# Weights of the output projection turned by VectorE and DMA, and small reorderings at both ends, in a two-layer conditional attention kernel

**Profiler page.** The page is one execution under the profiler, slowest core; times in us unless marked ns, Lnnn a source line. Parts: engine busy times, 40 slices in busy tenths (PEclk is TensorE's granted clock), DMA queues, the critical chain, the costliest instruction groups (busy, mean ns, idle before and its releaser), DMA issues.

```text
span 444.9 us, 13460 instructions
## 1 busy us (share of the span) xinstructions
PE 432.9 (97%) x5864; PEld 347.7 (78%) x5864; DVE 281.7 (63%) x352; ACT 129.6 (29%) x208; POOL 128.9 (29%) x79
## 2 busy tenths in 40 slices
PE   7999998999999999999999999999999999999997
PEld 5786876888878888788877888788887888888775
DVE  2738974688537865388726886268744687348732
ACT  2327252134132331324112340313313332113300
POOL 2103550165003630056100660027400562006500
PEclk9999999999999999999999999999999999999999
DMA  5994322433413442414224243133330322200242
GB/s 151 324 214 106 84 63 52 105 74 98 119 43 72 93 119 72 99 35 116 101 49 105 64 110 104 32 93 88 103 97 1 90 46 104 50 3 1 72 121 94
DMA packets 39962, 39.69 MB, mean 89 GB/s; under 512 B 9090, under 2 KB 25570, under 8 KB 39906
## 3 DMA queue, kind: packets, MB, share of 16 engines
q1 hardware_dynamic: 39042, 37.92, 32.9%
q10 hardware_dynamic: 672, 0.84, 0.7%
q0 software_dynamic: 192, 0.10, 0.1%
HBM read 13.66 MB, written 8.39 MB: 50 GB/s over the span
## 4 chain that ended last, share of the span: by engine, by line
PE 80%; DVE 8%; SPq 3%; DMA 3%; issue 2%; POOL 2%; ACT 2%; DVEq 0%; POOLq 0%
PE work L786 48%; PE work L827 19%; PE av L872 5%; PE score L855 5%; PE score L749 3%; SPq L225 2%; POOL prob L332 2%; DVE prob L562 2%; DVE rowmax L569 1%; DMA x_sb<-in_x_dram 1%; DVE probT L581 1%; DVE rowsum L573 1%; DMA attnT_h<-V 1%; ACT x L363 1%; DVE V L509 1%
## 5 line engine op out<-in xcount | busy, mean ns | idle before, releaser
L327 POOL TENSOR_TENSOR prob<-prob,rowmax 128x1024 f32<-128x1024 f32 x32 | 60.9, 1905 | 250.0 <-DVE rowmax L569 250.0
L332 POOL TENSOR_TENSOR prob<-prob,rowinv 128x1024 f32<-128x1024 f32 x32 | 62.9, 1965 | 29.1 <-DVE rowinv L575 28.9
L573 DVE TENSOR_REDUCE rowsum<-prob 128x16 f32<-128x1024 f32 x32 | 39.0, 1219 | 21.6 <-ACT prob L406 21.5
L562 DVE TENSOR_TENSOR prob<-score,mask 128x1024 f32<-128x1024 f32 x32 | 38.6, 1210 | 19.0 <-PE score L855 16.7
L786 PE MATMUL work<-wvT_h,x1T_l 128*128 128x512 f32 x124 | 49.4, 398 | 0.9 <-DVE wvT_l L514 0.9
L786 PE MATMUL work<-x1T_h,wqT_l 128*128 128x512 f32 x116 | 47.8, 412 | 1.8 <-DVE QT L554 1.2
L786 PE MATMUL work<-wvT_h,x1T_h 128*128 128x512 f32 x124 | 48.3, 390 | 0.0
L786 PE MATMUL work<-wvT_l,x1T_h 128*128 128x512 f32 x124 | 48.3, 390 | 0.0
L406 ACT ACTIVATE prob<-prob 128x1024 f32<-128x1024 f32 x32 | 33.9, 1058 | 48.9 <-POOL prob L327 48.9
L363 ACT ACTIVATE KT<-work 128x512 f32<-128x512 f32 x30 | 17.9, 598 | 101.1 <-PE work L786 100.5
L786 PE MATMUL work<-x1T_h,wkT_l 128*128 128x512 f32 x120 | 46.9, 391 | 0.0
(11 more groups left out here) (109 smaller groups left out, 665.8 us busy)
## 6 DMA issues: line engine op xcount, KB each, us to landing
probT<-probT SPq DMA_DIRECT2D x64, 128.0 KB, 2.3
out_dram<-x SPq DMA_DIRECT2D x32, 256.0 KB, 2.0
x_sb<-in_x_dram SPq DMA_DIRECT2D x30, 256.0 KB, 4.6
x1T<-turned_x SPq DMA_DIRECT2D x112, 64.0 KB
prob<-in_L_cond_Wk_dram SPq DMA_DIRECT2D x2, 512.0 KB, 7.6
x<-in_L_cond_Wv_dram SPq DMA_DIRECT2D x1, 1024.0 KB, 7.4
x<-in_L_cond_Wo_dram SPq DMA_DIRECT2D x1, 1024.0 KB, 9.1
attnT_h<-V SPq DMA_DIRECT2D x16, 64.0 KB
```

Source lines behind the costliest of these rows:

```text
L327: nc.gpsimd.tensor_tensor(prob[:, c], prob[:, c], broadcast(rowmax, c), ALU.subtract).then_inc(shifted, 1)
L332: nc.gpsimd.tensor_tensor(prob[:, c], prob[:, c], broadcast(rowinv, c), ALU.mult).then_inc(normed, 1)
L562: nc.vector.tensor_tensor(prob[:, c].rearrange("q (r p) k -> q r p k", r=R), score[:, :, n * 256:(n + 1) * 256].rearrange("q r (p k) -> q ...
L573: nc.vector.reduce_sum(rowsum[:, c, :], prob[:, c], AX_X).then_inc(summed, 1)
```

**Starting point.**

| what | before |
| --- | --- |
| time, median of 3 runs (lowest to highest) | 446.88 us (446.27 to 448.02) |
| the profiled execution: its time, and its span | 446.71 us, 444.9 us |
| TensorE busy | 432.9 us, 97% of the span |
| VectorE, ScalarE, GpSimd busy | 281.7, 129.6, 128.9 us |
| granted TensorE clock | full in all slices |
| TensorE busy in 0-5, 5-10, 10-15 us | 3.34, 3.54, 3.81 us |
| TensorE busy in 55-60, 60-65, 65-70 us | 4.65, 4.43, 3.75 us |
| TensorE busy in 425-430, 430-435, 440-445 us | 4.56, 4.42, 1.63 us |
| VectorE busy in 20-25, 25-30, 35-40, 40-45, 45-50, 50-55 us | 2.69, 1.72, 3.83, 5.00, 4.21, 4.91 us |

**Task.**

```python
# x: (64, 64, 512); L0_cond_weights: (200, 64, 64); Wq, Wk, Wv, Wo: (512, 512)
w = L0_cond_weights[itok]
x = x + einsum('bct,bcd->bdt', x, w)
q, k, v = (proj(x, W) for W in (Wq, Wk, Wv))    # 'bsd,ed->bse', 16 heads of 32
q = q * minimum(cond, 4.0)
scores = einsum('bhqd,bhkd->bhqk', q, k) / sqrt(32)
attn = softmax(where(causal, scores, finfo.min))
out = einsum('bhqk,bhkd->bhqd', attn, v)
x = x + einsum('bsd,ed->bse', out, Wo)
```

**Change tried.** wo is no longer transposed by TensorE. It is loaded ahead of the second group's x, VectorE turns it in 32x32 blocks into probT, which is idle so early, sixteen more DMAs of SyncE move the blocks into attnT_h, and ScalarE and VectorE split it into high and low, as for wv; wv's blocks are now moved into x1T. GpSimd's zeroing of a part of probT comes after those moves. ScalarE issues the first four prob moves. The third group's x and parameters are loaded after the x1T moves of group 1 are issued. The first group's eight parameter loads are shared out among the queues in another way. v3 of the first section is copied by VectorE. In the steady sections q0's scaling stands before the turning of the fourth prob chunk. In the last section the first scores stand before k2. The last output tile is made in two column halves, in two PSUM banks, each added and stored by itself. Renamings and semaphore declarations are left out here.

```diff
@@ -34,14 +34,13 @@
     FIRST = {"wq0": 0, "wq1": 1, "q0": 0, "wk0": 3, "q1": 2, "wk1": 1, "k0": 0, "wq2": 3, "k1": 2, "wq3": 1, "q2": 0,
-             "wk2": 3, "q3": 2, "wk3": 1, "k2": 0, "k3": 2, "wo0": 3, "v0": 0, "wo1": 1, "v1": 2, "wo2": 3, "v2": 0,
-             "wo3": 2, "v3": 1}
+             "wk2": 3, "q3": 2, "wk3": 1, "k2": 0, "k3": 2, "v0": 0, "v1": 1, "v2": 2, "v3": 0}
     STEADY = {f: n % 2 for n, f in enumerate("q0 k0 q1 k1 q2 k2 q3 k3 v0 v1 v2 v3 o0 o1 o2 o3".split())}
...
-    W0_SP, W0_ACT, W0_POOL = (0, 1, 4), (2, 3, 5), (6, 7)
+    W0_SP, W0_ACT, W0_POOL = (2, 4), (0, 1, 6), (3, 5, 7)
     W1_SP, W1_POOL = (0, 1, 2, 3), (4, 5, 6, 7)
...
@@ -188,9 +187,17 @@
         attn_done = sem("attn_done")
+        last_full = sem("last_full")
+        last_summed = sem("last_summed")
         y_moved = sem("y_moved")
...
+        def move_prob_on(engine):
+            for b2 in range(2):
+                q0, q1 = b2 * HALF, b2 * HALF + B32
+                engine.dma_start(probT[q0:q0 + B32, :, 2, :], probT[q1:q1 + B32, :, 1, :]).then_inc(probT_moved, 16)
+                engine.dma_start(probT[q0:q0 + B32, :, 0, :], probT[q0:q0 + B32, :, 1, :]).then_inc(probT_moved, 16)
...
@@ -228,20 +238,19 @@
                 sp.wait_ge(x1_turned, g * PAIRS).then_inc(moving, 1)
-                if not (isinstance(g, int) and g == 1):
+                if isinstance(g, int) and g == 1:
+                    sp.wait_ge(w_low["wv"], C)
+                else:
                     sp.wait_ge(x1T_low, g * C)
...
-            def move_wv():
-                sp.wait_ge(wv_turned, C)
-                move_turned(moved_wv, turned_wv, wv_moved)
+            def move_weight(k):
+                sp.wait_ge(w_turned[k], C)
+                move_turned(moved[k], turned_w[k], w_moved[k])
...
                 sp.wait_ge(turned, g * C + 2 * n + 2)
-                for b2 in range(2):
-                    q0, q1 = b2 * HALF, b2 * HALF + B32
-                    sp.dma_start(probT[q0:q0 + B32, :, 2, :], probT[q1:q1 + B32, :, 1, :]).then_inc(probT_moved, 16)
-                    sp.dma_start(probT[q0:q0 + B32, :, 0, :], probT[q0:q0 + B32, :, 1, :]).then_inc(probT_moved, 16)
+                move_prob_on(sp)
...
@@ -259,6 +268,7 @@
             sp.dma_start(raw["wk"][:, 2:4], w_chunks["wk"][:, 2:4]).then_inc(wk_loaded[1], 16)
+            sp.dma_start(raw["wo"], w_chunks["wo"]).then_inc(raw_loaded["wo"], 16)
...
@@ -266,15 +276,13 @@
                     load_w(1, W1_SP, [w_loaded] * GB)
-                    sp.dma_start(raw["wo"], w_chunks["wo"]).then_inc(raw_loaded["wo"], 16)
-                    move_wv()
+                    move_weight("wv")
+                    move_weight("wo")
+                    move_x1T(1)
...
                     load_x(2)
-                    load_w(2, range(1), [w_loaded] * GB)
-                    move_x1T(1)
-                    move_prob(0, 0)
-                    load_w(2, range(1, GB), [w_loaded] * GB)
+                    load_w(2, range(GB), [w_loaded] * GB)
                     return
...
@@ -293,14 +301,17 @@
-            sp.wait_ge(probT_zero, 1)
             section(section_first, 0)
...
             section(section_last, (G - 1) % GENS)
-            for p in range(PAIRS):
+            for p in range(PAIRS - 1):
                 store(epilogue, G - 1, (G - 1) % GENS, p)
-            sp.wait_ge(y_moved, 16 + 16 * PAIRS * G)
+            for half in range(2):
+                cols = slice(half * 256, (half + 1) * 256)
+                sp.wait_ge(last_summed, half + 1)
+                sp.dma_start(out_v[G - 1, 3][:, cols], gens[(G - 1) % GENS][:, 3, cols]).then_inc(y_moved, 16)
+            sp.wait_ge(y_moved, 16 + 16 * PAIRS * G + 16)
...
@@ -317,8 +328,6 @@
-            nc.gpsimd.memset(probT[:, :, 0, :], 0.0).then_inc(probT_zero, 1)
...
@@ -336,6 +345,10 @@
                     shift(g, c + 1)
+                    if isinstance(g, int) and g == 0 and c == 0:
+                        pool.wait_ge(w_moved["wo"], 16 * R * R)
+                        nc.gpsimd.memset(probT[:, :, 0, :], 0.0).then_inc(probT_zero, 1)
                     normalise(g, c)
...
@@ -355,9 +368,11 @@
             act.wait_ge(idx_loaded, 16)
-            for b in W0_ACT:
+            for b in W0_ACT[:2]:
                 load_one_w(act, 0, b, w0_loaded[b])
             act.dma_start(x_sb[HALF:P, 1], x_v[0, 1, :, 1]).then_inc(x0_loaded[1], 16)
+            for b in W0_ACT[2:]:
+                load_one_w(act, 0, b, w0_loaded[b])
...
@@ -373,10 +388,15 @@
-            def wv_hi(c):
-                act.wait_ge(wv_moved, 16 * R * R)
-                copy(wT_h["wv"][:, c, :].rearrange("q (p i b) -> q i p b", p=PAIRS, b=B32),
-                     moved_wv[:, c, :].rearrange("q (i p b) -> q i p b", p=PAIRS, b=B32)).then_inc(wv_high, 1)
+            def turned_high(k, c):
+                act.wait_ge(w_moved[k], 16 * R * R)
+                copy(wT_h[k][:, c, :].rearrange("q (p i b) -> q i p b", p=PAIRS, b=B32),
+                     moved[k][:, c, :].rearrange("q (i p b) -> q i p b", p=PAIRS, b=B32)).then_inc(w_high[k], 1)
+            def move_first_prob():
+                act.wait_ge(probT_zero, 1)
+                act.wait_ge(turned, 2)
+                move_prob_on(act)
...
@@ -385,8 +405,11 @@
-            def x1T_hi(g, c):
+            def x1T_hi(g, c, after=None):
                 if c == 0:
+                    if after is not None:
+                        act.wait_ge(full[after.bank("v3")], after.filled("v3"))
                     act.wait_ge(x1T_moved, g * (16 * R * R))
...
@@ -428,18 +451,16 @@
                 k_copy(sec, 3)
-                weight_high(sec, "wo", 0)
+                for c in range(C):
+                    turned_high("wo", c)
                 v_copy(sec, 0)
-                weight_high(sec, "wo", 1)
+                move_first_prob()
                 v_copy(sec, 1)
-                weight_high(sec, "wo", 2)
                 exp(0, 2)
                 v_copy(sec, 2)
-                weight_high(sec, "wo", 3)
                 exp(0, 3)
-                v_copy(sec, 3)
                 for c in range(C):
-                    x1T_hi(1, c)
+                    x1T_hi(1, c, section_first)
...
@@ -503,19 +524,18 @@
-            def turn_wv(c):
+            def turn_weight(k, c):
                 if c == 0:
-                    dve.wait_ge(raw_loaded["wv"], 16)
-                nc.vector.transpose(turned_wv[:, :, c, :], raw["wv"][:, c, :].rearrange("q (j a) -> q j a", a=B32)
-                                    ).then_inc(wv_turned, 1)
-            def wv_lo(c):
-                dve.wait_ge(wv_high, c + 1)
-                nc.vector.tensor_tensor(wT_l["wv"][:, c, :].rearrange("q (p i b) -> q i p b", p=PAIRS, b=B32),
-                                        moved_wv[:, c, :].rearrange("q (i p b) -> q i p b", p=PAIRS, b=B32),
-                                        wT_h["wv"][:, c, :].bitcast(F32).rearrange("q (p i b) -> q i p b", p=PAIRS,
-                                                                                 b=B32),
-                                        ALU.subtract).then_inc(wv_low, 1)
+                    dve.wait_ge(raw_loaded[k], 16)
+                nc.vector.transpose(turned_w[k][:, :, c, :], raw[k][:, c, :].rearrange("q (j a) -> q j a", a=B32)
+                                    ).then_inc(w_turned[k], 1)
+            def turned_low(k, c):
+                dve.wait_ge(w_high[k], c + 1)
+                nc.vector.tensor_tensor(wT_l[k][:, c, :].rearrange("q (p i b) -> q i p b", p=PAIRS, b=B32),
+                                        moved[k][:, c, :].rearrange("q (i p b) -> q i p b", p=PAIRS, b=B32),
+                                        wT_h[k][:, c, :].bitcast(F32).rearrange("q (p i b) -> q i p b", p=PAIRS, b=B32),
+                                        ALU.subtract).then_inc(w_low[k], 1)
...
@@ -556,6 +576,10 @@
+            def last_v(sec):
+                dve.wait_ge(full[sec.bank("v3")], sec.filled("v3"))
+                nc.vector.tensor_copy(V[:, 3, :], bank_of(sec, "v3")).then_inc(emptied[sec.bank("v3")], 1)
...
@@ -591,6 +615,13 @@
+            def last_residual(gen):
+                for half in range(2):
+                    dve.wait_ge(last_full, half + 1)
+                    cols = slice(half * 256, (half + 1) * 256)
+                    nc.vector.tensor_tensor(gens[gen][:, 3, cols], (bank_of(epilogue, "o3"), score[:, 0, :])[half][:, cols],
+                                            gens[gen][:, 3, cols], ALU.add).then_inc(last_summed, 1)
...
@@ -599,14 +630,17 @@
                 q_scale(sec, 0)
-                turn_wv(0)
+                turn_weight("wv", 0)
                 weight_low(sec, "wk", 0)
-                turn_wv(1)
-                turn_wv(2)
-                turn_wv(3)
+                for c in range(1, C):
+                    turn_weight("wv", c)
                 q_scale(sec, 1)
                 weight_low(sec, "wk", 1)
+                for c in range(2):
```

(62 more changed lines are left out.)

**Predicted.** TensorE, busy for 97% of the span, was taken as the bound. Gains of 2.2 + 0.9 + 1.2 + 0.5 + 0.6 = 5.4 us, less about 1.5 us returning as waits, net about 3.9: 443.0 us, range 440.6 to 445.6.

**Outcome.** New time over old: 1.0193, so slower.

The changed kernel takes 455.85 us (median of 4 runs, 454.67 to 456.54) against 446.86 us of the kernel before beside it: a ratio of 1.0193, with an interval of 1.0169 to 1.0217. It is slower by 9.0 us. The profiled execution took 454.67 us, the fastest of the four; its span is 453.0 us against 444.9 us, so what follows accounts for 8.1 of the 9.0 us.

A forecast was written before the change was run, and what follows sets the result against it.

The forecast's parts named there:

- The step on the start: First loads: one parameter load fewer before the last x loads starts those 1.26 us earlier; counted as 0.5 us gained.
- the wait ahead of the first attention: Between 39 and 60 us: TensorE waits for VectorE's four wo subtractions in a row; about 1.5 us of wo's gain returns.
- The wait for QT: Scaling q0 ahead of the second turned prob should close this TensorE wait, gaining 1.2 us.
- the wait for wvT_l: Putting the wv subtractions ahead of the turning of x1 should close this TensorE wait, gaining 0.9 us.
- the sixteen transposes of wo: Removed from TensorE; four hold it from 52.32 to 52.88 us, so four groups are worth about 2.2 us.
- The step that placed the turning of wo in VectorE's idle time: Near 22 to 27 us: turning wo on VectorE, about 2.5 us, falls where VectorE has idle time.
- The end: After the last matmul only half a tile is added: about 0.3 us, plus 0.3 of store and last attention wait.
- The strongest way to end slower: wo's moves on SyncE land some 5 us late; GpSimd's memset, normalising and x1T's moves slip; about 450 us.

**Why the prediction was wrong.**

**The main cause of the 9.0 us is the start.** With the first parameter loads shared out as before, and all the rest of the change kept, the kernel took 450.2 instead of 455.85 us: 5.65 us. One small load, issued behind an x load, landed 5.30 us after its issue, at 12.07 us; VectorE's queue stood on it for 3.44 us; TensorE idled 2.47 us for a copy behind it, and its clock was granted at half (0.50, which is 1.2 GHz) from about 14.3 to 21.2 us. With that idle time filled by matmuls nobody reads, the clock stayed full there and the time fell by 3.5 us to 452.31 us. The new sharing alone, put into the kernel before, cost only 0.9 us (447.74 against 446.82 us): the load landed at 10.91 us there, and the clock stayed full in eight of ten runs.

**The step on the start failed, in its sign.** It counted 0.5 us gained, as the last x loads would start 1.26 us earlier. They did start earlier, by 1.50 us on SyncE and 0.87 us on ScalarE. The step looked only at the load that came last before, and not at what stands behind an in-order VectorE if another one becomes last, nor at the clock.

**The rest costs 3.4 us** (450.2 us with the old sharing of the loads against 446.82 us), and what the runs show of it lies mostly at the wait ahead of the first attention. The prediction had this wait at 1.5 us: VectorE does the four subtractions of wo in a row, and the program lets TensorE go on only after all four. This step failed by its size. The wait was 3.3 us, 1.4 us for x1T_l followed (0.6 us before), and the clock was at half once more, from about 65.5 to 75.8 us. Two things were not in the sum. First, the subtractions of wo now read both inputs from SBUF instead of one from PSUM, and in their new places those of wv, wo and x1T coincide with GpSimd's work on prob. One of wo's took 2.39 us where the other three took about 0.68 us. With the old sharing of the loads and GpSimd's first subtractions cut to a sixteenth, the wo ones fell from 4.19 to 2.58 us together, TensorE's wait for them from 3.5 to 2.1 us, and the kernel took 2.9 us less (447.31 against 450.2 us). So even without most of this collision the wait was longer than the 1.5 us of the prediction. The Trainium skill, "SBUF — State Buffer", section "SBUF: two separate sides", has it that a VectorE instruction with two SBUF inputs and a GpSimd instruction that reads SBUF take one shared pair of ports as an exclusive lock, for the whole instruction. The trace of the changed kernel agrees: GpSimd's subtraction began at 61.74 us, while a VectorE one was under way, and took 2.28 instead of about 1.9 us, to 64.0 us; the next VectorE one began at 62.17 us and ended at 64.56 us, 0.5 us after it. Second, the half clock: with TensorE's idle time there filled by 4.7 us of useless matmuls, and the old sharing of the loads, the kernel took 2.2 us less (447.98 against 450.2 us) at full clock, though they delayed the attention by 1.8 us. These two gains overlap and are not to be added; how the 3.4 us divide between them is not shown.

**The gains that were forecast partly came.** The wait for QT (1.2 us) and the wait for wvT_l (0.9 us) are gone, and so are the sixteen transposes of wo. The prediction counted these at 2.2 us, by four groups of 0.56 us; the chain of waits of the kernel before puts a group of wq's transposes at 0.45 us, which for four groups is an estimate of 1.8 us. Against them stand a new wait of 1.1 us for wkT_l, since the first wv subtractions ahead of it took 3.2 us (with GpSimd's subtractions cut, they took 1.38 us and this wait was gone), and, where the start isn't late, one of 0.5 to 2.4 us for wqT_l, since VectorE stands on wo's data to turn it. The step that placed the turning of wo in VectorE's idle time missed this: VectorE had the time, but not the data. The end gave 1.5 us where 0.6 was forecast, mostly by waits of 1.4 us that are gone (0.4 us for the moves of prob, 1.0 us after the last attention).

**The strongest way to end slower** was named as late moves of wo on SyncE, which hold up GpSimd's zeroing. It was not that: the zeroing ended at 51.7 us, just as the first normalising could begin anyway (51.8 us). The moves of x1T behind them were issued only from 50.5 to 62.0 us, 7 to 8 us later than before, but ScalarE took up their data at 65.0 us right behind an exp, with no idle time for them.

**Open:** why the seventh parameter lands at 12.1 us in the changed kernel and at 10.91 us in the kernel before with the same sharing. It is not wo's early load: with this added as well, the parameter landed at 10.65 us and the kernel took 448.18 us at full clock. The traces show that in the changed kernel ScalarE issues this load at 6.77 instead of 6.33 us, while SyncE's large loads of the weights go out 0.26 us earlier (wk at 7.00 instead of 7.26). That more of them then goes ahead of it would explain the delay; this was not tried by itself. The gap was also longer because TensorE came to it 0.4 us earlier than in the kernel before with the same sharing.

**What to carry to other kernels.**

Before moving a small load to another queue, ask which in-order engine waits for it and what stands behind that wait: here the sharing with one 16 KB load that landed at 12.1 us cost 5.65 us in the changed kernel, and with the same load landing at about 11 us it cost 0.9 us in the kernel before. At a start where TensorE already has gaps, look at the granted clock of every stretch, not only at the waits; if a wait can't be removed, matmuls nobody reads can pay for themselves. When an operand moves from PSUM to SBUF, look at what GpSimd does at that time: the instruction count is unchanged and the time isn't.

**What the runs showed of the hardware.**

- After a stretch of 5 us with TensorE busy for 2.45 us, which held an idle gap of 2.47 us, the granted clock was 0.50. With the gap filled (4.57 us busy) it was 1.00. In the profiled run of the kernel before with the new sharing, a stretch with 2.89 us busy and a gap of 0.91 us was followed by a full clock; eight of the ten runs of that kernel have a mean clock of 0.999 to 1.000. The Trainium skill, "TensorE: Matmul & The Clock Gate", section "What's actually happening", says that only two levels are seen, 1.2 and 2.4 GHz. The rows agree: a clock between them (0.93, 0.55) is the mean of a stretch with a change in it, as stretches of 1 us before and after the change have 1.00 and 0.50.
- A VectorE subtraction of 128x512 with two SBUF inputs took 0.68 us, or 2.39 us when it met GpSimd's work on prob; GpSimd's took 2.28 instead of about 1.9 us.
- A VectorE copy of 64x64 elements took 0.91 us in the kernel before, at 6.05 us, beside GpSimd's zeroing of 128x1024 elements (5.97 to 6.91 us), and 0.19 us in the changed kernel, where that zeroing comes later.
- A 16 KB load took 5.30 us to land behind an x load on its queue, where the fastest of its kind took 2.6 us.
